# Four graph layers in one kernel: head sums turned by transposes, low parts shared in the drain, a buffer for each projection chunk

## The diff under test

Three things change. The two matmuls of a head group with the stacked identity (128x32 out each, which add the four partial sums while they turn them) become two plain transposes (128x128 out each) into the other half of the PSUM bank; VectorE then adds the four parts with one reduction of 256 columns and scales with one multiply of 64, which waits for the reduction. In the drain of the third stage every third low part (8 of 24) is made by VectorE and no longer by GpSimd. The projections' input has eight buffers for its eight chunks and no longer two: seven loads are issued ahead of the projections, the eighth behind the last save and ahead of the first query store.

```diff
-        x3c = [sb(f"x3c{b}", [P, CW], F32, early) for b in range(2)]
+        x3c = [sb(f"x3c{j}", [P, CW], F32, early) for j in range(NC)]
...
+        DRAIN2 = 2 * (UNITS * HC - LAG2)
+        low_by_dve = [r for r in range(DRAIN2, RS * HC) if r % 3 == 2]
...
             def load_x3c(j):
                 for b in range(2):
                     sp.wait_ge(x3_saved[b], 16 * (j + 1))
-                wait(sp, x3_turn, j - 1)
                 src = rest_dram[1, 2 * j:2 * j + 2, :, :].rearrange("c p n -> p c n")
-                sp.dma_start(x3c[j % 2][:, :].rearrange("p (c n) -> p c n", c=2), src).then_inc(x3c_in[j % 2], 16)
+                sp.dma_start(x3c[j][:, :].rearrange("p (c n) -> p c n", c=2), src).then_inc(x3c_in[j], 16)
...
-            for j in range(2):
+            for j in range(NC - 1):
                 load_x3c(j)
             sp.wait_ge(turn2, RS * HC)
             for n in range(2):
                 load_rows3(0, n)
             for jj in range(HC - 2, HC):
                 save_x3(jj)
+            load_x3c(NC - 1)
 
             for j in range(NC):
                 b = j % 2
-                if j + 2 < NC:
-                    load_x3c(j + 2)
...
             def head_natural(jj, g):
                 gg = HEADS * jj + g
                 pe.wait_ge(headt_out, gg + 1)
+                wait(pe, att_done, gg)
                 for i in range(HT):
-                    mm = pe.matmul(sums[:, C * i:C * i + C], headt[:, i * P:(i + 1) * P], stack[:, :],
-                                   start=True, stop=True)
+                    mm = pe.transpose(sums[:, HW + i * P:HW + (i + 1) * P], headt[:, i * P:(i + 1) * P], ident[:, :])
                 mm.then_inc(head_nat, 1)
...
             def mix_low(r):
+                if r in low_by_dve:
+                    return
                 pool.wait_ge(mix_hi_done, r + 1)
...
+            def mix_low(r):
+                if r in low_by_dve:
+                    dve.wait_ge(mix_hi_done, r + 1)
+                    dve.tensor_tensor(mix_lo[r % MIX][:, :, :], mix[r % MIX][:, :, :],
+                                      mix_hi[r % MIX][:, :, :].bitcast(F32), ALU.subtract).then_inc(mix_lo_dve, 1)
...
                 if 0 <= r < RS * HC:
                     mix_tiles(r + 1)
+                    mix_low(r - 1)
+                    mix_low(r)
...
-                        for i2 in range(HT):
-                            dve.tensor_scalar(att_v[:, i2, :, hd], sums[:, C * i2:C * i2 + C],
-                                              dinv[:, hd, i2:i2 + 1], None, ALU.mult).then_inc(att_done, 1)
+                        dve.tensor_reduce(group_sum[:, :, :],
+                                          sums[:, HW:2 * HW].rearrange("p (i g c) -> p i c g", i=HT, c=C), AX.X, ALU.add)\
+                            .then_inc(group_done, 1)
+                        dve.wait_ge(group_done, gg + 1)
+                        dve.tensor_tensor(att_v[:, :, :, hd], group_sum[:, :, :],
+                                          dinv[:, hd, :].rearrange("p (i o) -> p i o", o=1).broadcast_to([P, HT, C]),
+                                          ALU.mult).then_inc(att_done, 1)
```

More of the change, by code:

```diff
@@ L122, in graph_layers @@
         ident = sb("ident", [P, P])
-        stack = sb("stack", [P, C])
         ones = sb("ones", [P, 1])
@@ L240, in graph_layers @@
         dot_o = sb("dot_o", [P, D], F32, l3)
+        group_sum = sb("group_sum", [P, HT, C], F32, l3)
         qmax3 = sb("qmax3", [P, 2, NQ + 1], F32, l3)
@@ L254, in graph_layers @@
         late_in = sem("late_in")
-        N_LATE = 14
+        N_LATE = 13
         keep_in = [sem(f"keep_in{b}") for b in range(2)]
@@ L300, in graph_layers @@
         mix_lo_done = sem("mix_lo_done")
+        mix_lo_dve = sem("mix_lo_dve")
         mix_mm = sem("mix_mm")
@@ L314, in graph_layers @@
         x3_saved = [sem(f"x3_saved{b}") for b in range(2)]
-        x3c_in = [sem(f"x3c_in{b}") for b in range(2)]
+        x3c_in = [sem(f"x3c_in{j}") for j in range(NC)]
         q_saved = [sem(f"q_saved{b}") for b in range(2)]
@@ L335, in graph_layers @@
         dinv_chain = sem("dinv_chain")
+        group_done = sem("group_done")
         att_done = sem("att_done")
@@ L399, in counts, with low_count @@
             return at
+        DRAIN2 = 2 * (UNITS * HC - LAG2)
+        low_by_dve = [r for r in range(DRAIN2, RS * HC) if r % 3 == 2]
+        def low_count(r):
+            on_dve = sum(n <= r for n in low_by_dve)
+            return r + 1 - on_dve, on_dve
         def unit_at(place):
@@ L487, in _ @@
                 if (j, q) == (NC, 0):
-                    for t, name in ((stack, "stack"), (w1, "w1"), (wv, "wv"), (ws, "ws"), (wq, "wq"),
+                    for t, name in ((w1, "w1"), (wv, "wv"), (ws, "ws"), (wq, "wq"),
                                     (wk, "wk"), (bq, "bq"), (bk, "bk")):
@@ L734, in mix_product @@
                     pe.matmul(o, x2_lo[:, d], mix_hi[r % MIX][:, m, :], start=False, stop=False)
-                pe.wait_ge(mix_lo_done, r + 1)
+                if r in low_by_dve:
+                    pe.wait_ge(mix_lo_dve, low_count(r)[1])
+                else:
+                    pe.wait_ge(mix_lo_done, low_count(r)[0])
                 for m in range(2):
@@ L773, in turn_x3 @@
             def turn_x3(j):
-                pe.wait_ge(x3c_in[j % 2], 16 * (j // 2 + 1))
+                pe.wait_ge(x3c_in[j], 16)
                 if j == 0:
@@ L778, in turn_x3 @@
                 for i in range(CT):
-                    mm = pe.transpose(banks[0][:, i * P:(i + 1) * P], x3c[j % 2][:, i * P:(i + 1) * P], ident[:, :])
+                    mm = pe.transpose(banks[0][:, i * P:(i + 1) * P], x3c[j][:, i * P:(i + 1) * P], ident[:, :])
                 mm.then_inc(x3_turn, 1)
@@ L869, in values @@
                     if q == 0:
-                        wait(pe, att_done, HT * (HEADS * jj + g))
+                        wait(pe, att_done, HEADS * jj + g)
                     at = counts(jj, (HT * g, HT * g + 1), (q,))
@@ L1286, in residual3 @@
             def residual3(jj):
-                pool.wait_ge(att_done, HEADS * HT * (jj + 1))
+                pool.wait_ge(att_done, HEADS * (jj + 1))
                 pool.wait_ge(rest_loaded, 16 * (jj + 1))
@@ L1588, in _ @@
                     mix_tiles(r + 1)
+                    mix_low(r - 1)
+                    mix_low(r)
+                if r - 1 == RS * HC - 1:
+                    mix_low(r - 1)
                 if u == 7 and 2 <= jj <= HC:
@@ L1697, in step3 @@
                 if s == 3 and tile(jj, -1):
-                    dve.wait_ge(att_done, HEADS * HT * jj)
+                    dve.wait_ge(att_done, HEADS * jj)
                     dve.wait_ge(rest_loaded, 16 * jj)
@@ L1771 @@
                     .reshape(P, HEADS, 2, P).astype(np.float32),
-        "stack": np.tile(np.eye(C, dtype=np.float32), (4, 1)),
     }
```

## The program it belongs to

```python
# layer 3
adj_norm = dis[:, None] * adj * dis[None, :]
attn = softmax(beta * sim * adj, axis=1)
out = adj_norm @ x - x + sigmoid(alpha) * (attn @ x - x)

# layer 4: H = 4 heads of C = 32
q = (x @ Wq + bq).reshape(n, H, C)      # k, v alike
attn = einsum('nhc,mhc->hnm', q, k) / sqrt(C)
e = where(mask, 0, exp(attn - max))     # mask: adj == 0
alpha = e / denom
out = einsum('hnm,mhc->hnc', alpha, v)
out = transpose(out, (1, 2, 0)).reshape(n, C * H)
x_r = x @ Ws + bs
beta = sigmoid(concat([out, x_r, out - x_r]) @ Wb)
out = beta * x_r + (1 - beta) * out
```

## Where the time went without the edit

| | |
|---|---|
| median of 3 runs | 2012.14 us (2011.51 to 2013.12) |
| the profiled execution | 2012.65 us, span 2010.9 us |
| mean granted TensorE clock | 0.993 |
| busy, share of the span | PE 97%, weight loads 75%, DVE 86%, ACT 74%, POOL 53% |
| chain that ended last | PE 83%, DVE 7%, POOL 4%, ACT 2%, issue 2%, DMA 1% |
| 920 to 940 us (drain of the third stage) | PE busy 15.82 us, DVE 11.61, ACT 7.77, POOL 19.71 |
| 970 to 980 us (projections) | PE busy 9.17 us, DVE 5.33, ACT 4.51, POOL 3.67 |
| 1060 to 1080 us (fourth stage) | PE busy 20.00 us, DVE 17.12, ACT 18.85, POOL 10.89 |

### Its profile

One profiled execution on the slowest core, in us unless ns is written; L12 is line 12 of the kernel. 1 busy time (PEld: TensorE's weight loads), 2 busy tenths in 40 slices (PEclk: granted clock), 3 DMA queues, 4 the chain that ended last, 5 costly groups with the idle time before them and its releaser, 6 DMA issues.

```text
span 2010.9 us, 39708 instructions
## 1 busy us (share of the span) xinstructions
PE 1955.4 (97%) x14592; PEld 1506.0 (75%) x14592; DVE 1733.6 (86%) x3514; ACT 1485.2 (74%) x2001; POOL 1073.1 (53%) x704
## 2 busy tenths in 40 slices
PE   8999989998999999998899999999999999999997
PEld 3444577877999999997677777777777777777775
DVE  5998888988888888885689999999999989999996
ACT  0000167757878878875399999999999999999996
POOL 1322233234888888888554646555554556555421
PEclk9999989999999999999999999999999999999999
DMA  9888889968888888874723322233232232322300
GB/s 363 326 293 306 299 296 351 352 241 307 295 283 276 294 293 277 286 265 147 236 86 100 89 76 83 70 97 101 64 92 80 80 98 75 93 71 79 101 12 6
DMA packets 120750, 368.94 MB, mean 183 GB/s; under 512 B 10865, under 2 KB 34929, under 8 KB 120561
## 3 DMA queue, kind: packets, MB, share of 16 engines
q1 hardware_dynamic: 119792, 364.31, 54.0%
q0 software_dynamic: 768, 2.10, 0.3%
HBM read 355.88 MB, written 10.49 MB: 182 GB/s over the span
## 4 chain that ended last, share of the span: by engine, by line
PE 83%; DVE 7%; POOL 4%; ACT 2%; issue 2%; DMA 1%; SPq 0%; DVEq 0%; ACTq 0%; POOLq 0%
PE turned L861 23%; PE pair L844 13%; PE sums L878 12%; PE pair L645 10%; PE turned L717 5%; DVE low L1392 4%; PE pair L610 3%; PE pair L611 3%; PE pair L612 3%; PE turned L739 1%; PE sums L734 1%; PE turned L734 1%; PE sums L733 1%; PE sums L739 1%; PE turned L733 1%
## 5 line engine op out<-in xcount | busy, mean ns | idle before, releaser
L861 PE MATMUL turned<-ident,score 128*128 128x128 f32 x4096 | 526.3, 275 | 0.8 <-ACT probt L1137 0.4
L1128 ACT ACTIVATE score<-score,negmax 128x2048 f32<-128x2048 f32 x256 | 513.1, 2007 | 16.7 <-DVE negmax L1647 8.4
L861 PEld LDWEIGHTS turned<-ident,score 128*128 128x128 f32 x4096 | 465.3, 142 | 73.8 <-issue 36.1
L1137 ACT COPY probt<-turned 128x512 f32<-128x512 f32 x704 | 373.0, 594 | 75.6 <-PE turned L861 71.3
L1237 POOL TENSOR_TENSOR mix_lo<-mix,mix_hi 128x512 fp32r<-128x512 f32 x256 | 325.3, 1295 | 83.5 <-ACT mix_hi L1055 83.5
L1634 DVE CUSTOM_DVE_ANT_0 score<-pair,mask 128x1024 f32<-128x1024 f32 x256 | 306.9, 1219 | 29.7 <-PE pair L844 28.6
L1634 DVE CUSTOM_DVE_ANT_0 score<-pair,xb 128x1024 f32<-128x1024 f32 x256 | 307.1, 1219 | 28.3 <-PE pair L844 28.0
L844 PE MATMUL pair<-keys,qs 128*128 128x512 f32 x1024 | 328.4, 429 | 2.5 <-DVE qmax L1634 1.6
L1283 POOL TENSOR_SCALAR mask<-rows 128x1024 bf16<-128x1024 f32 x64 | 232.5, 3633 | 93.3 <-DMA rows<-in_adj_rows 90.2
L1283 POOL TENSOR_SCALAR xb<-rows 128x1024 bf16<-128x1024 f32 x64 | 232.5, 3633 | 72.3 <-DMA rows<-in_adj_rows 69.2
L878 PE MATMUL sums<-probt,xa 128*32 128x256 f32 x4096 | 247.8, 382 | 0.2 <-DVE probt L1642 0.2
(11 more groups left out here) (155 smaller groups left out, 3333.3 us busy)
## 6 DMA issues: line engine op xcount, KB each, us to landing
raw<-in_adj_cols SPq DMA_DIRECT2D x128, 1024.0 KB, 5.2
rows<-in_adj_rows SPq DMA_DIRECT2D x256, 512.0 KB, 4.8
cols<-in_adj_cols SPq DMA_DIRECT2D x128, 512.0 KB, 3.8
qs<-q_dram SPq DMA_DIRECT2D x128, 64.0 KB
q_dram<-q_out SPq DMA_DIRECT2D x8, 512.0 KB, 7.0
rest_in<-rest_dram SPq DMA_DIRECT2D x16, 256.0 KB, 5.8
xa<-in_x SPq DMA_DIRECT2D x4, 512.0 KB, 10.8
keep_xt<-in_x_t SPq DMA_DIRECT2D x8, 256.0 KB, 5.0
```

The costliest lines, as they stand in the source:

```text
L861: mm = pe.transpose(turned[slot][:, m * P:(m + 1) * P], score[s % 2][:, t * P:(t + 1) * P], ident[:, :])
L1128: act.activation(score[s % 2][:, m], score[s % 2][:, m], ACT.Exp, bias=negmax3[:, s % 2:s % 2 + 1], accum_out=den3[:, h, half_, i:i + 1]). ...
L1137: act.copy(probt[:, 4 * q:4 * q + 4, i * P:(i + 1) * P], turned[bank_no[STEPS * jj + s, q] % 3][:, :].rearrange("p (m n) -> p m n", m=4))\
```

## Measured

The kernel needs nearly the same time, 0.14% more.

| | before | after |
|---|---|---|
| median of 20 runs | 2011.84 us | 2015.3 us (2013.68 to 2017.31) |
| ratio | | 1.0014, 95% interval 1.0008 to 1.0021 |
| the profiled execution | 2012.65 us, span 2010.9 | 2013.76 us, span 2012.0 |

The account below looks back on a forecast made before the run. TensorE was taken to bound the fourth stage, GpSimd to pace the third stage's drain. Gains of 6 (head part, net), 4 (drain) and 8 us (buffers) sum to 18 us, from 2012.1 to about 1994 us, range 1986 to 2003.

Parts of the forecast that it names:

- Buffers for the projection chunks: Projections: a buffer for each chunk ends waits for chunk loads and reloads; 8 us, after 2 us off for the SyncE queue.
- Drain of the third stage with low parts shared: Third stage's drain, paced by GpSimd: giving a third of 24 low parts to VectorE is worth 4 us.
- Head transposes: Fourth stage, TensorE: two transposes take 0.22 us instead of 0.37; 0.15 us a group, 9.6 us in all.
- VectorE's head work: Fourth stage: 0.2 us more VectorE work a group, mostly hidden by TensorE's transposes and scores; 0.05 us a group lost.
- The other side: Fourth stage: half-rate reduction, value products wait 0.5 us longer in 64 groups; 32 us back, about 2017 us; slower 0.03.

## Review

### Why the prediction was wrong

The forecast was a gain of 18 us (1994 us); measured were 2015.3 us against 2011.8 us, 0.14% slower. Main cause: the new head work of VectorE, a reduction and a multiply that waits for it, stands directly ahead of a copy that the next value products need. It made the ordinary head group, the time from one group's head work to the next one's, 15.29 us in place of 15.19. In one of the four groups of a chunk, 15.92 us, the multiply ran into a GpSimd mask instruction besides. The fourth stage grew by 15.8 us and took back the 14.7 us that the stages ahead of it had gained. With the head part alone the kernel took 2027.6 us, without it 2001.3 us; with all its instructions kept, but the multiply moved behind the copy and two mask additions, and the value products waiting for the reduction, 1988.4 us.

Point by point:

- **Buffers for the projection chunks, 8 us forecast: right.** From the first low part of the keys to the first value products the traces show 7.9 us less; the wait of the key copies fell from 9.6 to 1.8 us. The later first query store doesn't show in the chain of waits.
- **Drain of the third stage with low parts shared, 4 us forecast: near.** From the last scores to the first keys 43.4 us pass in place of 46.6, 3.2 us less. Together with the buffers that is 11.1 us, and without the head part 11.2 us were timed.
- **Head transposes, 0.15 us a group saved on TensorE: right in half of the groups.** Two transposes take 0.22 us, as forecast, against 0.37 us. In two of the four groups of a chunk the next transposes followed that much earlier (their weight load 0.22 us behind that of the head sums in place of 0.36). In the other two they did not (0.37 us in both kernels), and eight transposes took 1.03 us in place of 0.91 in the one looked at. There the load starts 0.69 us behind the start of a ScalarE copy out of PSUM (0.59 us long), before 0.70 us; that it waits for the buffer which this copy frees fits, but no run tried it. The chain of waits showed TensorE without a gap, and I took each of its pieces as worth its length; near a second limit only 0.03 us of the 0.15 came through.
- **VectorE's head work, 0.05 us a group given back: this step failed.** The durations were near: the reduction was estimated at 0.42 us and took 0.42, the multiply at 0.2 and took 0.28. What was wrong is what they would hit. I asked only whether the value products would wait for `att`, and counted on TensorE's other work to hide 0.2 us. But VectorE runs in order, and its copy of transposed probabilities, needed one quad into the value products, came 0.61 us behind the start of the head work in place of 0.32. The value products took 2.43 us for 2.29 in the group looked at. That the queue behind counted, and not the wait that the profile named, a run showed outright: when the value products waited for the reduction alone, the kernel took 2016.4 us, no better, and the same idle time was put down to the copy.
- **The collision with GpSimd wasn't thought of at all.** The scalings before read PSUM and took 264 to 277 ns, always. The new multiply reads SBUF twice; in 14 groups it took 0.92 us in place of 0.28. With the mask instruction held back until the multiply was done, these groups fell from 15.92 to 15.28 us and the kernel to 2006.4 us. So of the 15.8 us, 14 x 0.64 = 9 are this collision. The other 7, about 0.11 us a group, are a balance: from the start of the value products to that of the scores behind them 2.41 us pass for 2.30 in every group, the first of the gate's dot products starts closer to a mask instruction and takes 0.72 us for 0.56, and the head sums give some of it back. The trace before already had such collisions: a small addition (`dsum`) took 0.16 us as a rule and up to 0.81 us in the first 0.9 us of a mask instruction. The Trainium skill, page "SBUF — State Buffer", section "Who interferes with whom", states that a VectorE instruction with two SBUF inputs contends with a GpSimd instruction that reads SBUF, and that one with at most one SBUF input, outside the two-port modes, doesn't. The trace agrees on the multiply (0.92 us against 0.28), and on a reduction of one SBUF tensor, which took 0.16 us there too. The same section counts `tensor_scalar` among those that can enter such a mode, and a scaling of one SBUF tensor was held up too (0.84 us against 0.25).
- **The other side had the right place and the wrong reason.** A reduction at half the rate was named as what could make the value products wait 0.5 us more in each group. The reduction was never long (423 to 426 ns); the multiply and the copy were what counted. That its 2017 us lies near the measured 2015.3 is luck. Its 28 us "at most won" are not its own rows either: 9.6 us of head sums, 4.4 us of waits for low parts and 11.3 us of waits for loads make 25.3.

Left open: in all kernels with the head part a chunk of the third stage takes 29.6 us in place of 29.8 (448.5 us from first to last scores in place of 451.6), though the head part changes none of its instructions. Without these 3 us, which nobody forecast, the change would have measured worse. The head part also drops a small tile (128 bytes a partition) that lies ahead of others; whether that is the cause wasn't tried. With the multiply moved, the fourth stage is 10 us shorter than before the change. Its trace tells where most of that comes from, in each chunk: 0.46 us from the head sums and the transposes behind them, and 0.26 us from the transposes behind the gate's dot products, the first of which now misses the mask instruction (0.29 us for 0.56). Whether the old scalings, moved in the same way, would have gained as much wasn't tried.

### What to carry to other kernels

Before a piece of work on an in-order engine is made longer, list what stands behind it in that engine's queue and who needs it; the wait that a profile names goes to the next in line when only that wait is removed. What the rest doesn't need soon, like a last multiply, goes behind such copies, into a place where the engine waits anyway: here that was worth 27 us with the same instructions. And when a VectorE instruction that read PSUM is replaced by one that reads SBUF alone, look at what GpSimd runs beside it. An instruction of one form that takes very different times in the trace before, as `dsum` did with 0.16 to 0.81 us, is the sign to look for.

### What the runs showed of the hardware

- Some VectorE instructions from SBUF to SBUF (the multiply, the scaling, `dsum`, the gate's dot product) are held when they start within the first 0.9 us of a GpSimd mask instruction (128x1024 f32 to bf16, 3.63 us): until about 0.9 us after that instruction's start, and not until its end. In the trace after, multiplies that start 3.97, 4.45, 4.52 and 4.57 us after the first of a pair of mask instructions take 0.92, 0.41, 0.35 and 0.32 us, and at 4.61 us and later 0.27 to 0.28: all that were held end near 4.9 us, while the second mask instruction runs from about 3.7 to 7.3 us. With the multiply moved, 15 of them start 0.9 to 3.4 us into a mask instruction and take 0.27 to 0.28 us. The section of the Trainium skill's page "SBUF — State Buffer" named above says that the one who comes second is blocked for the whole instruction of the other; here the measurement is shorter, by the start times that the profile gives for GpSimd.
- Not held in the same 0.9 us: the reduction `negmax` of one SBUF tensor (0.16 us, 28 times in the trace after), and the reciprocal `dinv` (0.16 to 0.17 us, 12 times with the multiply moved).
- A reduction of 256 PSUM columns to 64 (four strided parts) took 0.42 us every time, collision or not.
- Two scalings of 128x32 out of SBUF (about 0.25 us each) held the value products longer than one multiply of 128x64 (0.28 us): groups of 15.44 us in place of 15.29.
